# Making most of the second layer's weights while the first layer still runs, in a two-layer graph attention kernel

**Profiler page.** One profiled execution on the slowest core, in us unless ns is written; L12 is line 12 of the kernel. 1 busy time (PEld: TensorE's weight loads), 2 busy tenths in 40 slices (PEclk: granted clock), 3 DMA queues, 4 the chain that ended last, 5 costly groups with the idle time before them and its releaser, 6 DMA issues. The chain is left out here.

```text
span 1527.0 us, 36337 instructions
## 1 busy us (share of the span) xinstructions
PE 1445.0 (95%) x12870; PEld 1269.4 (83%) x12870; DVE 1213.1 (79%) x2779; ACT 891.2 (58%) x750; POOL 270.9 (18%) x336
## 2 busy tenths in 40 slices
PE   7676999999999999999999999993999999999998
PEld 7555888888888888888888888882888888888887
DVE  5987898888988888888998889935776666666665
ACT  6997888888888888888888888702100000000000
POOL 0001222212212212222122122104101001001001
PEclk9878999999999999999999999995999999999999
DMA  7479999999999999999999999632121211211210
GB/s 263 173 245 295 329 348 342 333 349 329 344 347 342 338 340 342 345 327 323 361 341 348 321 336 359 218 90 79 51 60 53 59 53 53 59 52 53 59 52 24
DMA packets 173877, 348.91 MB, mean 228 GB/s; under 512 B 78752, under 2 KB 124704, under 8 KB 141088
## 3 DMA queue, kind: packets, MB, share of 16 engines
q1 hardware_dynamic: 173280, 348.51, 69.6%
q10 hardware_dynamic: 576, 0.13, 0.0%
HBM read 302.45 MB, written 29.36 MB: 217 GB/s over the span
## 5 line engine op out<-in xcount | busy, mean ns | idle before, releaser
L1066 PE MATMUL psum<-wts_neg,masks 128*128 128x258 f16 x3968 | 882.2, 273 | 1.3 <-DVE masks L755 1.3
L1066 PE MATMUL psum<-wts_pos,masks 128*128 128x258 f16 x3968 | 882.2, 273 | 0.0
L465 ACT ACTIVATE present<-adj_in,sig_bias 128x2048 fp8e3<-128x2048 int32 x256 | 503.9, 1992 | 0.0
L1159 PE MATMUL psum<-wts_pos,masks 128*128 128x258 f16 x3968 | 443.7, 273 | 0.0
L1159 PEld LDWEIGHTS psum<-wts_pos,masks 128*128 128x128 fp8e4 x3968 | 386.5, 97 | 57.0
L1066 PEld LDWEIGHTS psum<-wts_neg,masks 128*128 128x128 fp8e4 x3968 | 386.0, 97 | 52.5 <-issue 1.5
L1066 PEld LDWEIGHTS psum<-wts_pos,masks 128*128 128x128 fp8e4 x3968 | 387.1, 98 | 50.0
L755 DVE TENSOR_SCALAR masks<-words 128x1024 uint16<-128x1024 uint16 x768 | 270.8, 422 | 108.5 <-PE psum L1159 44.2
L966 POOL TENSOR_TENSOR veps<-mv,eps 128x1 f32<-128x1 f32 x128 | 149.6, 1169 | 1145.6 <-DVE mv L801 1145.6
L473 ACT ACTIVATE edges<-s_row,neg_thr 128x2048 int8<-128x2048 f32 x128 | 255.3, 1994 | 66.4 <-DVE codes L670 66.4
L600 ACT COPY acc<-psum 128x258 f32<-128x258 f32 x64 | 24.0, 375 | 423.0 <-PE psum L1159 420.3
(11 more groups left out here) (119 smaller groups left out, 821.4 us busy)
## 6 DMA issues: line engine op xcount, KB each, us to landing
adj_in<-in_adj SPq DMA_DIRECT2D x256, 1024.0 KB, 6.7
words_dram<-words SPq DMA_DIRECT2D x64, 256.0 KB, 5.7
present<-words_dram SPq DMA_DIRECT2D x64, 256.0 KB, 2.6
xh_dram<-scratch SPq DMA_DIRECT2D x64, 128.0 KB, 5.8
masks<-in_x SPq DMA_DIRECT2D x16, 256.0 KB, 4.8
x_res<-in_x SPq DMA_DIRECT2D x64, 64.0 KB, 5.3
adj_in<-xh_dram SPq DMA_DIRECT2D x8, 512.0 KB, 7.1
x_res<-xh_dram SPq DMA_DIRECT2D x64, 64.0 KB, 1.8
```

Source lines behind the costliest of these rows:

```text
L465: nc.scalar.activation(present[:, q, :].bitcast(FLAG), adj_in[:, q, :], ACT.Sigmoid, bias=sig_bias[:, 0:1], scale=64.0, saturate=False).th ...
L1066: last = nc.tensor.matmul(acc_ps[b][kind][:, 0:COLS], stationary(masks[:, b, kind], j), wts[:, j, :], start=(n == 0), stop=(n == TILES - 1))
L1159: last = nc.tensor.matmul(acc_ps[b][0][:, 0:COLS], stationary(mask1(t, b), j), wts_pos[:, j, :], start=(j == 0), stop=(j == TILES - 1))
```

**Old kernel.**

| kernel before | us |
|---|---|
| timed, median (range) of 3 | 1530.94 (1528.82 to 1531.32) |
| profiled execution, its own time | 1529.17 |
| its span in the profile | 1527.0 |
| TensorE busy in the span | 1445.0 (95%) |
| TensorE busy in 1000 to 1020 us, granted clock | 20.00 of 20, 1.00 |
| TensorE busy in 1020 to 1040 us, granted clock | 8.75 of 20, 0.78 |
| TensorE busy in 1040 to 1060 us, granted clock | 5.96 of 20, 0.62 |
| TensorE busy in 1060 to 1080 us, granted clock | 15.75 of 20, 0.83 |
| TensorE busy in 1080 to 1500 us, granted clock | 420.00 of 420, 1.00 |

**Task.**

```python
# layer 0
h = node_features @ W.T + b_W
e = (h @ a1)[:, None] + (h @ a2)[None, :] + b_a[0]
e = jnp.where(e > 0, e, 0.2 * e)
scores = jnp.where(adjacency_matrix > 0, e, jnp.float32(NEG_INF))
h_prime = jax.nn.softmax(scores, axis=1) @ h
# layer 1
H = X @ W_fc + b_fc
scores = (H @ w_att[:d])[:, None] + (H @ w_att[d:])[None, :] + b_att
scores = jnp.where(A > 0, scores, jnp.float32(NEG_INF))
out = jax.nn.softmax(scores, axis=1) @ H
# together
x = _layernorm(x + layer0(x, adj))
x = _layernorm(x + layer1(x, adj))
```

**Change tried.** The nodes are split in two parts. For the first 56 tiles' nodes (seven groups of eight) the maximum of s_dst is taken within layer 0's third last iteration, by a TensorE transpose and a VectorE reduction in place of the GpSimd one. Their weights are made on VectorE and ScalarE between the steps of the last two iterations, into `wts_first`, which lies over `s2_row`. The last eight tiles' nodes get their own maximum and weights after the last layer-0 tile. Each layer-1 tile therefore sums into two PSUM banks (56 products and 8). ScalarE copies both, the first scaled by exp(first maximum - overall maximum), and VectorE adds them. The scale of the features comes from a bound made of the columns of W_fc and the bias, early in layer 0, in place of the measured largest |H|. TensorE begins layer 1 with three tiles instead of two, their 56 products first and the 8 later, with the last feature products placed between. GpSimd makes no weights any more. The diff's core:

```diff
-        slots1 = [wts_neg[:, :, :].rearrange("p t c -> p (t c)").bitcast(F32)[:, g * GJ * D:(g + 1) * GJ * D]
-                  for g in range(NG)]
+
+        FIRST = NG - 1
+        TA = GJ * FIRST
+        wts_first = s2_row[:, :].bitcast(F16)[:, 0:TA * COLS].rearrange("p (t c) -> p t c", c=COLS)
+        flat_edges = edges[:, :, :].rearrange("p q c -> p (q c)").bitcast(F32)
+        flat_present = present[:, :, :].rearrange("p q c -> p (q c)").bitcast(F32)
+        slots1 = (flat_edges[:, 0:GJ * D], flat_edges[:, GJ * D:2 * GJ * D], flat_present[:, GJ * D:2 * GJ * D],
+                  codes[:, :, :].rearrange("p b c -> p (b c)").bitcast(F32))
+        y1_on_dve = (0, 1)
...
+        top_ps, square_ps = bank[5][:, 0:P], bank[4]
+        acc1_ps = [(bank[0], bank[1]), (bank[2], bank[3]), (bank[4], bank[5])]
...
-            for t in range(TILES - 4, TILES):
-                iteration(t, fed=False, turned=t + 2 < TILES, stored=t + 1 < TILES)
+            for t in range(TILES - 4, TILES - 2):
+                iteration(t, fed=False)
...
-            for b in range(2):
-                sp.wait_ge(words_stored[b], 16 * JH)
+            for g in range(FIRST):
+                load_h1(g)
+            iteration(TILES - 2, fed=False, turned=False)
             sp.wait_ge(edges_high, TILES)
             for t in range(2):
+                sp.wait_ge(words_stored[t], 16 * JH)
                 load_words(t, t, first=True)
-            sp.wait_ge(xh_stored[0], 16 * (JH - 1))
-            sp.wait_ge(xh_stored[1], 16 * (JH - 1))
-            for g in range(NG - 1):
-                load_h1(g)
+            iteration(TILES - 1, fed=False, turned=False, stored=False)
+            for b in range(2):
+                sp.wait_ge(xh_stored[b], 16 * (JH - 1))
+            sp.dma_start(h1_all[:, TA:TILES - 2, :],
+                         xh_dram[TA:TILES - 2, :, D:2 * D].rearrange("t p d -> p t d")).then_inc(h1_in[FIRST], 16)
+            load_x1(0, 0, first=True)
+            load_words(2, 0)
+            load_words(3, 1)
             for t in range(TILES - 2, TILES):
                 store_xh(t)
             for b in range(2):
                 sp.wait_ge(xh_stored[b], 16 * JH)
-            load_h1(NG - 1)
-            for t in range(2):
-                load_x1(t, t, first=True)
-
-
-            for t in (0, 1):
-                load_words(t + 2, t)
+            load_x1(1, 1, first=True)
...
-            for t in range(TILES - 3, TILES):
-                iteration(t, last=True)
+            def high_first(g):
+                if g == 0:
+                    act.wait_ge(branch_made, TILES)
+                if g in y1_on_dve:
+                    act.wait_ge(y1_dve, g + 1)
+                else:
+                    act.wait_ge(h1_in[g], 16)
+                    if g >= len(slots1):
+                        act.wait_ge(lo1, g - len(slots1) + 1)
+                    slot = slots1[g % len(slots1)].rearrange("p (j d) -> p j d", d=D)
+                    for j in range(GJ):
+                        last = nc.scalar.mul(slot[:, j, :], h1_all[:, GJ * g + j, :],
+                                             vK[:, 0, GJ * g + j:GJ * g + j + 1])
+                    last.then_inc(y1_act, 1)
+                    act.wait_ge(y1_act, g - len(y1_on_dve) + 1)
+                high_half(wts_first, slots1[g % len(slots1)], g, 1.0 / LO).then_inc(hi1, 1)
+
+            iteration(TILES - 3, last=True)
+            act.wait_ge(shifted, 1)
+            nc.scalar.activation(v[:, 0, 0:TA], s_dst[:, 0:TA], ACT.Exp, bias=top[:, 1:2]).then_inc(exp_out, 1)
+            for g in y1_on_dve:
+                high_first(g)
+            act.wait_ge(scaled, 2)
+            act.wait_ge(words_turned[1], 16 * JH)
+            high_first(2)
+            iteration(TILES - 2, last=True)
+            high_first(3)
+            high_first(4)
+            iteration(TILES - 1, last=True)
+            high_first(5)
             copy_x1T(TILES - 2)
+            high_first(6)
             copy_acc(TILES - 1)
             copy_x1T(TILES - 1)
...
+            act.wait_ge(shifted, 2)
+            nc.scalar.activation(v[:, 0, TA:TILES], s_dst[:, TA:TILES], ACT.Exp, bias=top[:, 3:4]).then_inc(exp_out, 1)
+            nc.scalar.activation(scale_first[:, :], top[:, 0:1], ACT.Exp, bias=top[:, 3:4]).then_inc(scale_made, 1)
+            act.wait_ge(y1_dve, len(y1_on_dve) + 1)
+            high_half(wts_neg, slots1[0], FIRST, 1.0 / LO).then_inc(hi1, 1)
...
+                first, rest = acc1_ps[2 if n == 2 else b]
+                nc.scalar.mul(acc[:, b, 0:COLS], first[:, 0:COLS], scale_first[:, 0:1])
+                nc.scalar.copy(acc[:, b, COLS:2 * COLS], rest[:, 0:COLS]).then_inc(acc1_copied, 1)
...
-                src = acc[:, b, 0:COLS]
-                if two_branches:
-                    chained(nc.vector.tensor_tensor(total[:, :], acc[:, b, 0:COLS], acc[:, b, COLS:2 * COLS], ALU.add))
-                    src = total[:, :]
+                chained(nc.vector.tensor_tensor(total[:, :], acc[:, b, 0:COLS], acc[:, b, COLS:2 * COLS], ALU.add))
+                src = total[:, :]
...
+            def largest(nth, last):
+                dve.wait_ge(h1_made, last)
+                nc.vector.tensor_reduce(top[:, 2:3], s_dst[:, 0:last], AX.X, ALU.max).then_inc(max1_in, 1)
+
+            def shift(nth):
+                dve.wait_ge(max1_out, nth)
+                at = 2 * nth - 2
+                step(nc.vector.tensor_reduce(top[:, at:at + 1], top_ps, AX.X, ALU.max))
+                nc.vector.tensor_scalar(top[:, at + 1:at + 2], top[:, at:at + 1], -1.0, None, ALU.mult).then_inc(
+                    shifted, 1)
+
+            def scaled_v1(first, last):
+                nc.vector.tensor_scalar(vK[:, 0, first:last], v[:, 0, first:last], k1[:, 2:3], None, ALU.mult).then_inc(
+                    scaled, 1)
+
+            def denominators1(first, last):
+                step(nc.vector.tensor_scalar(vD[:, 0, first:last], v[:, 0, first:last], TOP, None, ALU.mult))
+                step(nc.vector.tensor_scalar(dn[:, 0, first:last, 0], vD[:, 0, first:last], 1.0 / LO, None, ALU.mult))
+                step(nc.vector.scalar_tensor_tensor(dn[:, 0, first:last, 1], dn[:, 0, first:last, 0], -LO,
+                                                    vD[:, 0, first:last], ALU.mult, ALU.add))
+
+            def product1(g):
+                dve.wait_ge(h1_in[g], 16)
+                product(nc.vector, slots1[0 if g == FIRST else g], 0, g, h1_all).then_inc(y1_dve, 1)
+
+            def low1(g):
+                dve.wait_ge(hi1, g + 1)
+                low_half(wts_neg if g == FIRST else wts_first, 0, slots1[0 if g == FIRST else g % len(slots1)],
+                         g).then_inc(lo1, 1)
+
+            def join_words1(t, b, nth):
+                dve.wait_ge(words_landed[b], nth)
+                flat = words[:, b].rearrange("p k i -> p (k i)")
+
+                nc.vector.scalar_tensor_tensor(flat, words_in[:, b, :], 1, words_in[:, b, :],
+                                               ALU.logical_shift_right, ALU.bitwise_or).then_inc(any_made, 1)
+
+            def unpack1(t, b, older=False):
+                dve.wait_ge(any_made, t + 1)
+                if older:
+                    dve.wait_ge(acc1_done, t - 1)
+                unpack(words[:, b], mask1(t, b), 0).then_inc(masks1_made, 1)
+
+            def iteration(n, u=0, masked=True, coded=True, branched=True, beside=(), after=()):
                 t = 2 * u + n
                 if masked:
...
+                if n == 2:
+                    bound_features()
                 if coded:
                     make_edges_high(n + 2, u)
                     make_codes(n + 2, u)
-                fold_tile(fold, t - 1, 1 - n % 2, True, acc_copied, x_res_landed[(n - 1) % 2],
+                fold_tile(fold, t - 1, 1 - n % 2, cst[:, 5:6], acc_copied, x_res_landed[(n - 1) % 2],
                           16 * (u + (n - 1) // 2 + 1), stats_made)
+                for job in after:
+                    job()
                 if branched:
                     make_branch(n + 3, u)
                 if n >= 2:
...
-            iteration(TILES - 3, branched=False)
-            iteration(TILES - 2, coded=False, branched=False)
-            iteration(TILES - 1, masked=False, coded=False, branched=False)
+            iteration(TILES - 3, branched=False, after=(lambda: largest(1, TA),))
+            shift(1)
+            dve.wait_ge(signs_made, 2 * TILES)
+            dve.wait_ge(exp_out, 2)
+            scaled_v1(0, TA)
+            dve.wait_ge(scaled, 2)
+            product1(0)
+            product1(1)
+            denominators1(0, TA)
+            low1(0)
+            iteration(TILES - 2, coded=False, branched=False, after=(lambda: low1(1), lambda: low1(2)))
+            dve.wait_ge(acc_done, TILES - 1)
+
+            def masks1_first(t):
+                join_words1(t, t, 16)
+                unpack1(t, t)
+
```

(171 more changed lines are left out.)

34 lines of the change are left out of this document (10 added, 24 removed).

**After the run.** The edit saved 1.2% of the run time.

| kernel | timed median (range), us | against the kernel before, 95% interval | span in the profile |
|---|---|---|---|
| before | 1529.88 (1528.09 to 1531.32) | 1 | 1527.0 |
| after | 1510.78 (1509.27 to 1513.39) | 0.9875 [0.9859, 0.9891] | 1507.7 |

The change saves 19.1 us; 23.7 us were forecast, and the time lies inside the range. The median before has four runs here, where the one ahead of the prediction (1530.94) had three. The spans differ by 19.3 us.

A forecast was written before the change was run, and what follows sets the result against it. TensorE was taken to set the time: 35.5 us lost between the layers, less 2.5, 1, 6, 1.5 and 0.8, gives 23.7 us saved, about 1507.5 us. Range 1499 to 1516 us.

The forecast's parts named there:

- 35.5 us lost: Between layer 0's last and layer 1's second tile, TensorE loses about 35.5 us to weight waits and lower clock; nearly all goes.
- wait for the transposed features in layer 0's second last tile: ScalarE makes a weight group ahead of the copy that TensorE's feature product there waits for; estimated cost 2.5 us.
- border: Between layer 0 and layer 1, waits were to cost 1 us.
- wait for tile 3's mask: In layer 1, tile 3's mask comes only after fold and normalise of tile 0, leaving a hole of about 6 us.
- second copy and add at the very end: At the end of layer 1, ScalarE's second copy and VectorE's add were to cost 0.8 us.
- one allowance for the clock: Named with the hole at tile 3: 1 to 2 us for clock, taken as 1.5 us in the sum.
- The fear for the other side: In layer 1, longer fold and second copy exceed the slack; VectorE sets 7.7 us a tile, about 1541 us; slower 0.04.

**Why the prediction was right, and promised 4.6 us too much.**

**The main cause.** TensorE had nothing to multiply between the layers until layer 1's weights were made; the change makes seven eighths of them while layer 0's last tiles still keep TensorE busy. With the first part's weights made by the same instructions but after layer 0, the kernel took 1531.27 us, no faster than before (ratio 1.0006, interval 0.9997 to 1.0016), and TensorE waited 20.1 us for weights. With them made within layer 0 it waited for none and took 1510.78 us (ratio 0.9875). The kernel before had a third wait in the gap, 9.6 us for layer 0's last normalised tile. It is 1.5 us now, because with weights at hand TensorE does 48 products of layer 1 ahead of it. TensorE's timeline after the change:

```profile
1032.59 5.53 PE L1219 MATMUL psum<-s_row,masks 128*128 128x258 f16 x48
1039.59 0.33 PE L1143 MATMUL psum<-eye_sb,scratch 128*128 128x128 f32 x1 [1.47 <-DVE scratch L832]
```

**The gap and what could be saved of it.** The prediction took the 49.8 us between the copies of layer 0's last and layer 1's second tile, less 14.3 us of products, as 35.5 us lost. The traces bear it out: of the 19.3 us between the spans, 35.5 are this gap, and 16.2 are taken off again by five items.

| item taken off | forecast, us | measured, us |
|---|---|---|
| wait for the transposed features in layer 0's second last tile, with the clock behind it | 2.5 | 4.8 |
| border: wait for the last normalised tile, small products between | 1 | 2.4 |
| wait for tile 3's mask, with the clock behind it | 6 + 1.5 | 6.0 + 1.7 |
| second copy and add at the very end | 0.8 | 0.8 |
| layer 0 late ahead of the stretch | none | 0.5 |
| sum | 11.8 | 16.2 |

The forecast in full was 35.5 - 11.8 = 23.7, and 1530.94 - 23.7 is 1507.2, where the prediction said about 1507.5. The time missed that by only 3.3 us, though the saving was 4.6 us short, because the kernel before was itself timed 1.1 us lower (1529.88, four runs) than the 1530.94 it was reckoned from. The border is 1056.61 - 1032.79 = 23.82 us less 192 products at 443.7/3968 us each, 21.47, so 2.35. Tile 3 is the fourth of layer 1. The 0.5 us is 986.03 - 985.56. The end is the last copy to the end of the span: 1527.0 - 1520.92 = 6.1 before and 1507.7 - 1500.77 = 6.9 after.

**The term that was too small.** The wait in the second last tile was seen: ScalarE makes the third weight group ahead of the copy that TensorE's feature product needs. The wait measured 2.8 us against 2.5. But it was priced as a wait alone. TensorE resumed, and 0.6 us later its clock fell to half of its 2.4 GHz (0.50 in 1008 to 1010 us) for some 3.4 us: 16 products stood 0.215 us apart in place of 0.112, 1.7 us of the further 2.0 that were lost. With ScalarE's two copies put ahead of the weight group, both wait and fall were gone (42.07 us for the stretch in place of 46.76). The prediction's one allowance for the clock, 1.5 us in the sum, stood behind the hole at tile 3 and was used up there. The Trainium skill, "TensorE: Matmul & The Clock Gate", section "HAM oscillation — how this bites in real kernels", describes a loop in which TensorE waits 3 to 5 us for a DMA between short bursts of products, and each burst then starts at the cold clock. This trace agrees for the 6.0 us wait for tile 3's mask, behind which the clock was 0.50 at once; behind the 2.8 us wait, shorter than the page's, the work started at the full clock and the fall came 0.6 us later.

**The border.** The wait there was 1.5 us, and the feature, maximum and mean products that now stand between the mask products took the rest of the 2.4 us; the prediction had 1 us for all.

**The hole at tile 3.** The prediction said that tile 3's mask comes only after fold and normalise of tile 0 (VectorE's finishing of a tile), and these only after the products with the late group, the weights of the last eight tiles of nodes. It put the hole at about 6 us (4.2 + 2.6 + 1 - 2 = 5.8); it measured 6.0, and term by term as forecast. From ScalarE's copy of tile 0 at 1054.82 to the fold are 0.9 us, fold and normalise take 4.0, join and unpack 2.7, against 1.7 us of products left. VectorE's timeline after the change:

```profile
1055.69 0.43 DVE L812 TENSOR_TENSOR scratch<-acc 128x258 f32<-128x258 f32 x1 [4.99 <-ACT acc L627]
...
1059.71 1.22 DVE L942 SCALAR_TENSOR_TENSOR words<-present 128x1024 uint16<-128x1024 uint16 x1
1060.97 1.43 DVE L782 TENSOR_SCALAR masks<-words 128x1024 uint16<-128x1024 uint16 x4
```

The late group's weights themselves were in time: VectorE had the last of them ready at 1047.48 + 1.22 = 1048.7, 5.0 us ahead of the first product that uses them (1053.72). What held the fold was TensorE's order, which puts tile 0's last 8 products behind the 168 products of three tiles with the first seven groups, and VectorE idled 5.0 us for it. With the masks of tiles 3 and 4 made first, tile 3 ended 7.2 us behind tile 2, not 14.9, and the kernel took 1502.08 us (ratio 0.9814, 0.9797 to 0.983).

**VectorE in steady layer 1.** The fear for the other side was that the add makes VectorE the slower engine, at 7.7 us a tile, a figure for which the prediction gave no working. The tiles from the fourth to the last took (1500.77 - 1071.48)/60 = 7.155 us each. Over 400 us, from 1084 to 1484, its busy time rose from 275.35 to 298.54 us, 0.41 us for each of 56 tiles, and what it idled for TensorE ahead of the unpacking fell from 40.9 to 15.6 us. TensorE was busy for 400.00 us in both. The slack was 0.7 us a tile and is 0.3. That is less than such an add takes (0.42), so I estimate that another operation of this size would make VectorE the slower engine; it was not tried.

**What the prediction did not ask: how much of the gap was GpSimd's.** With GpSimd's reduction and groups given to the other engines and nothing made early, the kernel before took 1518.41 us (ratio 0.9924, 0.9907 to 0.9941), 11.8 us less. So the early making is worth about 20 us against the change's own method in the open (1531.27 against 1510.78), but 7.6 us against the best method that was tried in the open (1518.41 - 1510.78). The change's own division of the groups (five on ScalarE, 3.42 us each) is good only when hidden.

**What to carry to other kernels.**

A gap between two stages that waits for a global maximum can be closed by taking the maximum of what is known, making the weights from it under the running stage, and rescaling once per tile; here that emptied 20 us of waits for weights at 0.8 us of cost at the end and 0.42 us per tile on an engine with slack. Work slipped into a busy stage should stand behind the small copies that the bound engine waits for, not ahead of them: one group too early cost 4.8 us. Before that, see what the gap is worth when its own work is done better: other engines alone gave 11.8 us here. After a gap is closed, look at once for the next thing in the same engine's program order; one mask behind one fold was worth 7.7 us.

**What the runs showed that was not expected.**

- The granted clock fell after a short wait, when the work had already resumed. After the wait of 2.8 us in layer 0's second last tile it was still 0.96 in the stretch 1006 to 1008 us, 0.50 from 1008 to 1010 and 0.68 from 1010 to 1012; the wait cost 4.8 us in all. In TensorE's timeline the products go from 0.11 us apart to 0.21:

```profile
1007.25 0.49 PE L1149 MATMUL psum<-w_sb,rep 128*128 128x128 f32 x2 [2.76 <-ACT rep L510]
...
1007.69 0.27 PE L1134 MATMUL psum<-wts_pos,masks 128*128 128x258 f16 x1
1007.80 0.37 PE L1134 MATMUL psum<-wts_neg,masks 128*128 128x258 f16 x1
1007.96 0.42 PE L1134 MATMUL psum<-wts_pos,masks 128*128 128x258 f16 x1
1008.17 0.42 PE L1134 MATMUL psum<-wts_neg,masks 128*128 128x258 f16 x1
```

  After the wait of 1.5 us at the layer border the clock stayed at 1.00:

```profile
1036.00:1040.00 4.00, 2.53 (x23) 1.97 (x22) 3.06 (x8) 0.04 (x1) 2.05 (x3) 1.00 0.00 0
```

- Most of GpSimd's time on the path is shown as time between its instructions. In its timeline of the kernel before, the reduction over partitions has 0.37 us behind 5.83 us of issue, and its first product begins only after 7.11 us more of issue. The profile's spans on GpSimd are rough, so the split between issue and work is not shown by this; what VectorE's rows show is that it idled 6.46 us for the reduction. VectorE had made what the first product multiplies by (`vK`) at 1047.7, 5.7 us before that product began.

```profile
1045.95 0.37 POOL L986 PARTITION_ALL_REDUCE cst<-cst  x1 [5.83 <-issue]
1053.43 5.45 POOL L250 TENSOR_TENSOR wts_neg<-adj_in,vK 128x1024 f32<-128x1024 f32 x2 [7.11 <-issue]
```

  Why it starts late there was not tried; moving both kinds of work off GpSimd took 11.8 us away together. Each alone was not timed; in the traces the maxima came 5.2 us sooner and the groups behind them took 6.3 us less.
